# Swin block, 8 cores: value, projection and mixing matmuls on four 64x64 tiles, the mixed result in the banks of the turned probabilities, and the first stage and the last attention stage reordered

## The chip, the cores and the metric

One Trainium2 chip, all 8 of its cores, each with its own eighth of the data. Nothing is exchanged between cores. The metric is the device time of the slowest core in microseconds. Engines: PE (TensorE), ACT (ScalarE), DVE (VectorE), POOL (GpSimd) and SP (which only issues transfers here). Everything is float32.

## The reference

```python
B, H, W, C = 4, 128, 128, 48; WIN = 8; HEADS = 3; HD = 16; HID = 192
h = layernorm(x, norm1_g, norm1_b)
hw = windows of 8x8 tokens of h                     # (Bw, 64, 48)
q, k, v = split(hw @ qkv_w + qkv_b)                 # 3 heads of 16
attn = softmax(q * SCALE @ k.T + rel_pos_bias)      # 64x64 per head and window
x = x + (attn @ v) @ proj_w + proj_b
h2 = layernorm(x, norm2_g, norm2_b)
return x + gelu(h2 @ fc1_w + fc1_b) @ fc2_w + fc2_b
```

## The kernel before

**Tiling.** A core takes 4 batches (BATCHES) of 32 windows. Four windows make a unit: two windows' tokens on the 128 partitions (index a or b, 64 rows each), twice in the columns. A batch has two parts of four units, a part has two pairs (`PAIRS` = 4 pairs per batch, p = 0 to 15 over the kernel). All four compute engines run one hand-written order each, tied by semaphores, with 8 PSUM banks: `scores_ps`, `probs_t_ps` and `pair_ps` with two banks each, `mixed_ps` and `single_ps` with one each.

**The life of a pair p.** PE makes the scores (`scores`, L524, 8 matmuls of 64 rows by 64 columns by 192, on four 64x64 tiles); DVE adds the position bias and takes the row maximum (`top`, L1043, L1048); POOL subtracts the maximum (`lower`, L449); ACT takes the exponential (`exp`, L812); PE transposes the probabilities (`turn_probs`, L538, six 128x128 transposes, three for each half e of the pair); ACT copies the two halves out (`probs_t_out`, L780, one instruction per half); PE mixes the values (`mix`, L554: 12 matmuls of 128 rows, 64 columns and 34 moved columns; each waits for its own half of the copies); DVE divides by the sums (`normalise`, L1056, L1062), which lie in two further columns of the same product. A matmul of float32 is two MATMUL and two LDWEIGHTS records in the trace, a transpose is one of each.

**Around the pairs.** Per part PE projects queries and keys (`project_qk`, L501) and values (`project_v`, L510: 8 matmuls of 128x64 by 96 columns; ACT writes them out in two instructions of 64 partitions, L804, into block-diagonal `v_blocks`). After a batch's four pairs PE transposes the heads (`turn_heads`, L561) and projects them (`project_heads`, L569, 8 matmuls of 97x64 by 96 columns per half batch), DVE adds them to the residual (`add_proj`, L1083) and takes the statistics of the second norm.

**The order in the loop over batches n on PE** (L631 on), with p = 4n: scores(p), queries and keys of part 1, turn_probs(p-1), project_v(0), mix(p-1), scores(p+1), turn_heads twice, turn_probs(p), project_v(1), mix(p), scores(p+2), turn_tokens twice (L489), turn_probs(p+1), project_heads, mix(p+1), scores(p+3), queries and keys of the next batch, turn_probs(p+2), project_heads, mix(p+2). On ACT the copies of turn_probs(p+2) stand behind the copy of queries and keys (`qk_out`, L786, 1024 columns) and the last head's keys (`last_head_k`, L791).

**The last attention stage.** Behind the loop PE does three fc1 chunks of the first MLP half (L587, L593), turn_tokens2(1) (L577), turn_probs(15), mix(15), turn_heads, fc2(0) (L602), the two last project_heads, the fc1 chunks of half 1, turn_tokens2(2), and then the loop over MLP halves r = 2 to 7: turn_tokens2(r+1), fc1 of r, fc2 of r-1. DVE in this stage: add_proj, two late_stats (L960, 8 groups each), normalise(14), normalise(15), tokens2_rest(1, 1) (L1072, two instructions), add_bias(0) (L1121), add_proj, late_stats, add_proj, late_stats, add_mlp(0, 0) (L1114), tokens2_rest(2, 0), and then the loop. ACT: the Gelu of fc1 (L841), tokens2_out (L818 and L822 twice: the copies of a turned half before it can be multiplied). turn_tokens2 writes the one bank `turn2_ps`, so each waits until DVE's tokens2_rest of the half before it is done.

**The first stage.** While the input lands, PE multiplies zeros (`keep_warm`, L611: two matmuls of 512 columns before the first weights are in, one after) and then does turn_tokens (L489, 8 transposes) as soon as the first normed tokens are there.

## Time and profile before

| | us |
|---|---|
| median of 3 runs (lowest to highest) | 127.88 (127.08 to 127.96) |
| the profiled execution, its own time | 127.47 |
| span of its slowest core (core 0), first to last instruction | 125.6 |
| spans of the eight cores | 125.6, 124.1, 123.6, 124.6, 124.1, 123.2, 123.1, 124.2 |
| core 0: busy PE, DVE, ACT, POOL | 108.9, 91.8, 86.8, 73.9 |

The time of an execution is 1.87 us more than the span of its slowest core (127.47 less 125.6). A row of the timeline gives start and length in us, engine, line, operation, what is written from what, shapes, the number of instructions, and in brackets how long the engine was idle before and what it waited for. A row's length goes from the first start to the last modelled end, so the rows of PE overlap; the distance of two rows' starts is the time that the first takes.

### The profile page before, as it was taken

What the parts mean: (1) busy time and instruction counts of PE and PEld (TensorE: products, weight loads), DVE (VectorE), ACT (ScalarE), POOL (GpSimd) and SP (SyncE); (2) the same over time, 40 slices, a digit from 0 to 9 for tenths busy, and PEclk for the clock granted to TensorE, in tenths of its full rate; (3) what the DMA queues carried; (4) which work ended last, traced back from release to release, by engine and by line L of the source; (5) the groups of instructions that cost most, each with busy time, mean ns of one, the idle gap of its engine ahead of it and who ended that gap; (6) DMA issues with size and microseconds to landing.
All of it is one profiled execution on the core that took longest, in us unless ns stands there. A gap on an engine that the chain in (4) does not pass through costs nothing.

```text
span 125.6 us, 4154 instructions; the slowest of 8 cores (123.1 to 125.6 us)
## 1 busy us (share of the span) xinstructions
PE 108.9 (87%) x1682; PEld 85.9 (68%) x1682; DVE 91.8 (73%) x264; ACT 86.8 (69%) x169; POOL 73.9 (59%) x142
## 2 busy tenths in 40 slices
PE   5747797996999998999989999786973999999990
PEld 2116665873789877888877878675953788888790
DVE  5776276999879996899969799993894428566611
ACT  4023737698689989589895899789464837887710
POOL 7082718766884488655895675889998991000000
PEclk9985559999999999999999999999999599999998
DMA  4999800000000000000000000000001010121113
GB/s 96 182 291 332 317 23 0 0 5 0 0 8 0 3 5 5 0 0 5 3 0 5 5 0 0 5 0 0 5 0 63 0 36 32 63 68 63 36 35 125
DMA packets 3346, 5.70 MB, mean 45 GB/s; under 512 B 256, under 2 KB 2688, under 8 KB 3200
## 3 DMA queue, kind: packets, MB, share of 16 engines
q1 hardware_dynamic: 3328, 5.45, 14.6%
q8 instruction: 13, 0.21, 0.7%
q14 instruction: 5, 0.04, 0.1%
HBM read 3.88 MB, written 1.57 MB: 43 GB/s over the span
## 4 chain that ended last, share of the span: by engine, by line
PE 67%; ACT 11%; DVE 9%; POOL 6%; DMA 3%; issue 2%; SPq 0%; DVEq 0%; POOLq 0%; ACTq 0%
PE probs_t_ps L602 12%; PE scores_ps L524 10%; PE mixed_ps L554 8%; PE probs_t_ps L538 6%; PE single_ps L510 5%; PE pair_ps L501 4%; PE pair_ps L489 4%; PE scores_ps L593 4%; POOL lowered L449 4%; DMA x_in<-x_front 3%; PE scores_ps L587 3%; PE pair_ps L561 3%; ACT qk_t L786 2%; PE pair_ps L577 2%; PE single_ps L569 2%
## 5 line engine op out<-in xcount | busy, mean ns | idle before, releaser
L449 POOL TENSOR_TENSOR lowered<-biased,row_top 128x768 f32<-128x768 f32 x16 | 23.6, 1474 | 18.6 <-DVE row_top L1048 18.6
L1043 DVE TENSOR_TENSOR biased<-scores_ps,other_weights 128x768 f32<-128x768 f32 x16 | 15.3, 955 | 3.9 <-PE scores_ps L524 3.8
L780 ACT ACTIVATE probs_t<-probs_t_ps 128x384 f32<-128x384 f32 x32 | 13.9, 486 | 4.5 <-PE probs_t_ps L538 4.2
L812 ACT ACTIVATE probs<-lowered 128x768 f32<-128x768 f32 x16 | 13.5, 846 | 4.8 <-POOL lowered L449 4.8
L1072 DVE TENSOR_TENSOR tokens_both<-pair_ps,tokens_both 64x512 fp32r<-64x512 f32 x16 | 11.0, 689 | 7.2 <-ACT tokens_both L822 7.1
L554 PE MATMUL mixed_ps<-v_blocks,probs_t 128*64 128x34 f32 x384 | 13.7, 222 | 2.8 <-ACT probs_t L780 2.8
L602 PEld LDWEIGHTS probs_t_ps<-other_weights,hidden 128*64 128x64 f32 x384 | 14.1, 144 | 2.6 <-issue 2.6
L1048 DVE TENSOR_REDUCE row_top<-biased 128x12 f32<-128x768 f32 x16 | 15.3, 953 | 0.6
L554 PEld LDWEIGHTS mixed_ps<-v_blocks,probs_t 128*64 128x64 f32 x384 | 13.0, 138 | 3.8 <-issue 3.2
L524 PE MATMUL scores_ps<-k_blocks,qk_t 64*64 64x192 f32 x256 | 14.8, 348 | 0.6 <-DVE k_blocks L1032 0.6
L602 PE MATMUL probs_t_ps<-other_weights,hidden 128*64 128x48 f32 (+1 forms) x384 | 14.9, 238 | 0.0
L538 PE MATMUL probs_t_ps<-first_weights,probs 128*128 128x128 f32 x96 | 13.7, 278 | 1.2 <-ACT probs L812 1.2
L538 PEld LDWEIGHTS probs_t_ps<-first_weights,probs 128*128 128x128 f32 x96 | 10.5, 141 | 4.6 <-ACT probs L812 3.8
L1032 DVE TENSOR_TENSOR k_blocks<-qk_t,scores_ps 128x512 f32<-128x512 f32 x16 | 10.8, 678 | 2.5 <-ACT qk_t L869 2.5
L331 POOL TENSOR_TENSOR normed<-centred,rstd 128x384 f32<-128x384 f32 x14 | 11.5, 831 | 0.4
L524 PEld LDWEIGHTS scores_ps<-k_blocks,qk_t 64*64 64x64 f32 x256 | 8.5, 137 | 2.2 <-DVE k_blocks L1032 1.0
L1114 DVE TENSOR_TENSOR x<-probs_t_ps,x 128x384 f32<-128x384 f32 x8 | 4.4, 556 | 7.3 <-PE probs_t_ps L602 7.3
L786 ACT ACTIVATE qk_t<-pair_ps 128x1024 f32<-128x1024 f32 x7 | 7.2, 1028 | 3.8 <-PE pair_ps L501 3.8
L822 ACT ACTIVATE tokens_both<-pair_ps 64x512 fp32r<-64x512 f32 x16 | 9.4, 588 | 0.2
L501 PE MATMUL pair_ps<-tokens_t,wqkv 64*64 64x256 f32 (+1 forms) x128 | 9.3, 415 | 0.0
L841 ACT ACTIVATE hidden<-scores_ps 128x512 f32<-128x512 f32 x16 | 8.7, 601 | 0.2
L818 ACT ACTIVATE tokens_high<-pair_ps 128x512 fp32r<-128x512 f32 x8 | 4.8, 604 | 5.6 <-PE pair_ps L577 5.6
(102 smaller groups left out, 217.8 us busy)
## 6 DMA issues: line engine op xcount, KB each, us to landing
x<-x_back SPq DMA_DIRECT2D x1, 1536.0 KB, 12.6
out<-x SPq DMA_DIRECT2D x8, 192.0 KB, 2.0
x_in<-x_front SPq DMA_DIRECT2D x3, 384.0 KB, 8.1
other_weights<-other SPq DMA_DIRECT2D x1, 472.0 KB, 7.8
x_in<-x_front SPq DMA_DIRECT2D x2, 192.0 KB, 3.2
first_weights<-first SPq DMA_DIRECT2D x1, 241.5 KB, 4.3
```

What stands on the lines that cost most here:

```text
L331: return eng.tensor_tensor(target[:, :, js, :], window_tokens(source[:, :, :])[:, :, js, :], broadcast(windows(roots[:, :])[:, :, js], 3, ...
L449: pool.tensor_tensor(lowered[:, p % 2, :, :], biased[:, p % 2, :, :], broadcast(row_top[:, p % 2, :], 2, TOK), ALU.subtract).then_inc(lowe ...
L501: mm = pe.matmul(qk_of(bank)[PAD * a:PAD * a + PAD, b, m, columns], wqkv[rows, PAD * m:PAD * m + PAD], tokens_t[rows, quads, TOK * a:TOK * ...
L524: mm = pe.matmul(scores_ps[TOK * b:TOK * b + TOK, a, at:at + HEADS * TOK], qk_t[rows, part, 0, pair, b, TOK * e:TOK * e + TOK], k_blocks[r ...
L538: mm = pe.transpose(probs_t_ps[:, e, 128 * h:128 * h + 128], probs[:, p % 2, e, h, :, :].rearrange("p a t -> p (a t)"), ident)
L554: mm = pe.matmul(mixed_ps[rows, at:at + MIX], probs_t[:, e, h, rows], v_blocks[:, part, 2 * pair + e, h, b, :], start=True, stop=True)
L602: mm = pe.matmul(fc2_ps[half][rows, C2 * m + own.start:C2 * m + own.stop], hidden[:, half, chunk, 128 * m + rows.start:128 * m + rows.stop ...
L780: act.activation(turned_probs_out(e), turned_probs(e), ACT.Copy).then_inc(probs_t_ok, 1)
L812: act.activation(probs[:, p % 2, :, :, :, :].rearrange("p e h a t -> p a (e h) t"), lowered[:, p % 2, :, :].rearrange("p (a eh) t -> p a e ...
L1043: dve.tensor_tensor(biased[:, p % 2, :, :].rearrange("p (ae h) t -> p ae (h t)", h=HEADS), scores_ps[:, :, 0:2 * HEADS * TOK].rearrange("p ...
L1048: dve.tensor_reduce(row_top[:, p % 2, :], biased[:, p % 2, :, :], AX.X, ALU.max).then_inc(max_ok, 1)
L1072: return dve.tensor_tensor(tokens2_both[other, half, a, :], turn2_ps[own, :], tokens2_both[own, half, a, :].bitcast(F32), ALU.subtract)
```

## The change

**Four 64x64 tiles.** `project_v`, `mix` and `project_heads` no longer use block-diagonal operands of 128 (97) rows and two windows' columns. Each matmul is cut into two of 64 rows, one for each row half of the array, whose results go to different banks: 16 matmuls by 48 columns in project_v and project_heads, 24 by 17 columns in mix. `v_rows` has no zero blocks, so ACT's `v_out` is one instruction of 128 partitions. The new `single_ps` and the bank beside it are one tile `shared_ps`.

**Mixed in unused columns.** `mixed_ps` is no bank of its own now, but columns 384 to 485 of the two banks of `probs_t_ps`. So `turn_probs(p)` waits first until DVE has read the mixed pair before (`heads_ok` >= p, which mix waited for until now), and `mix(p)` waits for both halves of the copies before its first matmul.

**heads** get a padded layout of 64 columns per window with the ones of the bias in it; `turn_heads` transposes 128 columns (96 before); the ones are made by a memset on POOL.

**First stage.** 6, 4 and 4 short matmuls of zeros (128 columns) behind the existing one, behind turn_tokens and behind project_qk.

**Last attention stage.** On PE turn_tokens2(2) moves ahead of the last two project_heads and the fc1 chunks of half 1; on ACT the copies of turned half 2 move ahead of these chunks' Gelus; on DVE tokens2_rest(2, 0) moves ahead of the last projection's add, and the two adds become one of 768 elements with both late_stats behind it.

The diff, cut to its core:

```diff
-MIX = 2 * HD + 2
+MIX = HD + 1
-QKV = 2 * PAD + C2
+QKV = 2 * PAD + C
...
-        mixed_ps, single_ps = ps("mixed_ps"), ps("single_ps")
+        shared_ps = ps2("shared_ps")
+        mixed_ps = probs_t_ps[:, :, HEADS * 128:HEADS * 128 + 2 * HEADS * MIX]
+        single_ps = shared_ps[:, 0, :]
...
+        SHORT_TOKENS, SHORT_TURNED, SHORT_PROJECTED = 6, 4, 4
...
             pool.wait_ge(first_centred_ok, 2)
-            pool.memset(heads_t[C2:C2 + 1, :, :], 1.0).then_inc(ones_made, 1)
-            pool.wait_ge(ones_made, 1)
+            pool.memset(heads[:, :, :, :, :], 0.0).then_inc(heads_zeroed, 1)
+            pool.wait_ge(heads_zeroed, 1)
+            pool.memset(heads[:, :, :, :, C:C + 1], 1.0).then_inc(ones_made, 1)
...
             def project_v(part):
                 for u in range(UNITS):
-                    for a in range(2):
-                        rows = slice(TOK * a, TOK * a + TOK)
-                        mm = pe.matmul(single_ps[rows, C2 * u:C2 * u + C2], tokens_t[:, UNITS * part + u, rows],
-                                       wqkv[:, 2 * PAD:QKV], start=True, stop=True)
+                    for b in range(2):
+                        for a in range(2):
+                            rows, tokens = slice(PAD * b, PAD * b + PAD), slice(TOK * a, TOK * a + TOK)
+                            mm = pe.matmul(shared_ps[tokens, b, C * u:C * u + C],
+                                           tokens_t[rows, UNITS * part + u, tokens], wqkv[rows, 2 * PAD:QKV],
+                                           start=True, stop=True)
...
             def turn_probs(p):
+                wait(pe, heads_ok, p)
                 wait(pe, probs_ok, p + 1)
...
             def mix(p):
-                wait(pe, heads_ok, p)
+                wait(pe, probs_t_ok, 2 * p + 2)
                 for e in range(2):
-                    wait(pe, probs_t_ok, 2 * p + e + 1)
                     for h in range(HEADS):
                         at = MIX * (HEADS * e + h)
-                        for b in range(2):
-                            rows = slice(TOK * b, TOK * b + TOK)
-                            mm = pe.matmul(mixed_ps[rows, at:at + MIX], probs_t[:, e, h, rows],
-                                           v_blocks[:, part, 2 * pair + e, h, b, :], start=True, stop=True)
+                        for a in range(2):
+                            for b in range(2):
+                                rows, queries = slice(TOK * a, TOK * a + TOK), slice(TOK * b, TOK * b + TOK)
+                                mm = pe.matmul(mixed_ps[queries, a, at:at + MIX], probs_t[rows, e, h, queries],
+                                               v_rows[rows, part, b, 2 * pair + e, h, :], start=True, stop=True)
...
-            def project_heads(bank, half):
+            def project_heads(half, at=0):
                 for m in range(HALF):
-                    for b in range(2):
-                        rows = slice(64 * b, 64 * b + 64)
-                        mm = pe.matmul(bank[rows, C2 * m:C2 * m + C2], heads_t[:, HALF * half + m, rows], wproj,
-                                       start=True, stop=True)
+                    for a in range(2):
+                        for part in range(2):
+                            rows, tokens = slice(PAD * a, PAD * a + PAD), slice(64 * part, 64 * part + 64)
+                            mm = pe.matmul(shared_ps[tokens, a, at + C * m:at + C * m + C],
+                                           heads_t[rows, HALF * half + m, tokens], wproj[rows, :],
+                                           start=True, stop=True)
...
             keep_warm(WARM_AFTER)
+            keep_warm_short(SHORT_TOKENS)
             pe.wait_ge(first_pads, 1)
...
                 turn_tokens(half)
+            keep_warm_short(SHORT_TURNED)
...
             project_qk(pair_ps, 0, 2, 2).then_inc(qk_mm, 1)
+            keep_warm_short(SHORT_PROJECTED)
...
             wait(pe, hidden_ok, CHUNKS)
             fc2(0)
-            wait(pe, heads_t_ok, 2 * BATCHES)
-            project_heads(mixed_ps, 0)
-            project_heads(single_ps, 1)
             wait(pe, tokens2_t_ok, 2)
             wait(pe, tokens2_block_ok, 2)
+            wait(pe, normed2_ok, 3)
+            turn_tokens2(2)
+            wait(pe, heads_t_ok, 2 * BATCHES)
+            project_heads(0)
+            project_heads(1, HALF * C)
             for chunk in range(CHUNKS):
                 fc1_chunk(1, 1, chunk)
-            wait(pe, normed2_ok, 3)
-            turn_tokens2(2)
...
             heads_out(single_ps, 2 * BATCHES - 1)
+            wait(act, turned2, 3)
+            tokens2_out(0)
             for chunk in range(CHUNKS):
                 gelu(1, 1, chunk)
-            wait(act, turned2, 3)
-            tokens2_out(0)
...
             add_bias(0)
-            add_proj(BATCHES - 1, mixed_ps, 0)
+            tokens2_rest(2, 0)
+            add_last_proj()
             late_stats(BATCHES - 1, 0)
-            add_proj(BATCHES - 1, single_ps, 1)
             late_stats(BATCHES - 1, 1).then_inc(stats_ok, 1)
             dve.wait_ge(biased2_ok, 1)
             dve.wait_ge(fc2_mm, 1)
             add_mlp(0, 0)
-            tokens2_rest(2, 0)
```

## Rows read from the trace of the kernel before

**Rows 1.** The cores: span and mean granted clock, core 7.
```profile
core 7: 124.2 us, clock 0.982
```

**Rows 2.** Stages of core 0: stretch, length, busy time of each engine, PEclk.
```profile
31.00:48.00 17.00, 16.23 (x296) 13.33 (x296) 15.31 (x39) 14.45 (x29) 11.98 (x21) 1.00 0.01 3
...
94.00:97.40 3.40, 1.20 (x8) 1.08 (x9) 1.69 (x3) 1.82 (x5) 2.96 (x10) 1.00 0.17 58
97.40:100.80 3.40, 3.40 (x31) 2.55 (x31) 1.38 (x2) 2.73 (x6) 3.36 (x3) 0.50 0.00 0
```

**Rows 3.** The timeline of core 0, one steady pair, turn_probs to the next scores.
```profile
58.91 0.82 PE L538 MATMUL probs_t_ps<-first_weights,probs 128*128 128x128 f32 x6
...
59.44 0.87 ACT L780 ACTIVATE probs_t<-probs_t_ps 128x384 f32<-128x384 f32 x2
...
59.66 0.88 PE L569 MATMUL single_ps<-other_weights,heads_t 97*64 97x96 f32 x16
...
60.37 0.84 PE L554 MATMUL mixed_ps<-v_blocks,probs_t 128*64 128x34 f32 x24
...
61.14 0.88 PE L524 MATMUL scores_ps<-k_blocks,qk_t 64*64 64x192 f32 x16
```

**Rows 4.** The timeline of core 0 around the wait for qk_out on ACT.
```profile
45.08 1.04 PE L501 MATMUL pair_ps<-tokens_t,wqkv 64*64 64x256 f32 x16
...
47.66 0.85 ACT L780 ACTIVATE probs_t<-probs_t_ps 128x384 f32<-128x384 f32 x2
...
48.28 0.89 PE L554 MATMUL mixed_ps<-v_blocks,probs_t 128*64 128x34 f32 x24 [0.54 <-ACT probs_t L780]
...
49.10 0.88 PE L524 MATMUL scores_ps<-k_blocks,qk_t 64*64 64x192 f32 x16
```

**Rows 5.** The weight loads (PEld) that start from 53.06 to 53.145 us, core 0.
```profile
53.06 0.21 PEld L524 LDWEIGHTS scores_ps<-k_blocks,qk_t 64*64 64x64 f32 x8
```

**Rows 6.** The timeline of core 0, the last pair.
```profile
82.98 1.85 DVE L960 BATCH_NORM_STATS2 stats<-x 128x6 f32<-128x48 f32 x16
...
84.99 0.36 DVE L1062 TENSOR_TENSOR heads<-mixed_ps,inv_sum 128x192 f32<-128x192 f32 x1
...
85.91 0.89 PE L554 MATMUL mixed_ps<-v_blocks,probs_t 128*64 128x34 f32 x24 [0.38 <-ACT probs_t L780]
...
87.61 0.61 PE L561 MATMUL single_ps<-first_weights,heads 128*96 128x128 f32 x4 [0.81 <-DVE heads L1062]
```

**Rows 7.** The timeline of core 0, from fc2(0) to turn_tokens2(4).
```profile
88.16 1.80 PE L602 MATMUL probs_t_ps<-other_weights,hidden 128*64 128x96 f32 x48
...
93.65 0.60 ACT L818 ACTIVATE tokens_high<-pair_ps 128x512 fp32r<-128x512 f32 x1
...
94.75 1.39 DVE L1072 TENSOR_TENSOR tokens_both<-pair_ps,tokens_both 64x512 fp32r<-64x512 f32 x2 [0.44 <-ACT tokens_both L822]
...
96.20 0.66 PE L577 MATMUL pair_ps<-first_weights,normed 128*128 128x128 f32 x4 [2.65 <-DVE tokens_both L1072]
...
101.66 0.66 PE L577 MATMUL pair_ps<-first_weights,normed 128*128 128x128 f32 x4
```

**Rows 8.** Groups of instructions of the page: count, busy us, mean ns, idle before.
```profile
L1043 DVE TENSOR_TENSOR biased<-scores_ps,other_weights 128x768 f32<-128x768 f32 x16 | 15.3, 955 | 3.9 <-PE scores_ps L524 3.8
...
L1114 DVE TENSOR_TENSOR x<-probs_t_ps,x 128x384 f32<-128x384 f32 x8 | 4.4, 556 | 7.3 <-PE probs_t_ps L602 7.3
```

**Rows 9.** The timeline of PE on core 7, the first stage.
```profile
7.61 1.91 PE L611 MATMUL single_ps<-warm_zeros 128*128 128x512 f32 x2
9.38 1.57 PE L489 MATMUL pair_ps<-first_weights,normed 128*128 128x128 f32 x8
```

**Rows 10.** The timeline of PE on core 0, the first mix (clipped).
```profile
22.44 0.38 PE L554 MATMUL mixed_ps<-v_blocks,probs_t 128*64 128x34 f32 x8
```

**Rows 11.** The timeline of PE on core 2, the first mix (clipped).
```profile
20.43 0.38 PE L554 MATMUL mixed_ps<-v_blocks,probs_t 128*64 128x34 f32 x8
```

**Rows 12.** A stage of core 1, columns as in rows 2.
```profile
94.40:97.80 3.40, 1.73 (x10) 1.52 (x11) 1.38 (x2) 1.82 (x4) 2.92 (x10) 1.00 0.17 58
```

More of the change, by code:

```diff
@@ L611, in keep_warm, with keep_warm_short @@
                     pe.matmul(single_ps[:, :], warm_zeros[:, 0:128], warm_zeros[:, :], start=True, stop=True)
+            def keep_warm_short(matmuls):
+                for _ in range(matmuls):
+                    pe.matmul(single_ps[:, 0:128], warm_zeros[:, 0:128], warm_zeros[:, 0:128], start=True, stop=True)
             pe.wait_ge(warm_zeroed, 1)
@@ L616, in _ @@
             pe.wait_ge(first_weights_in, 16)
-            pe.matmul(mixed_ps[:, 0:QKV], wqkv_mix, wqkv_raw, start=True, stop=True).then_inc(wqkv_mm, 1)
+            pe.matmul(shared_ps[:, 1, 0:QKV], wqkv_mix, wqkv_raw, start=True, stop=True).then_inc(wqkv_mm, 1)
             keep_warm(WARM_AFTER)
+            keep_warm_short(SHORT_TOKENS)
             pe.wait_ge(first_pads, 1)
@@ L800, in v_out @@
                 wait(act, mixed_mm, 2 * part - 2)
-                for a in range(2):
-                    rows = slice(TOK * a, TOK * a + TOK)
-                    dst = v_blocks[rows, part % 2, :, :, :, HD * a:HD * a + HD].rearrange("p u h b d -> p (u h) b d")
-                    ins = act.activation(dst, single_ps[rows, 0:UNITS * C2].rearrange(
-                        "p (uh b d) -> p uh b d", b=2, d=HD), ACT.Copy)
-                ins.then_inc(v_ok, 1)
+                act.activation(v_rows[:, part % 2, :, :, :, 0:HD].rearrange("p b u h d -> p b (u h) d"),
+                               shared_ps[:, :, 0:UNITS * C].rearrange("p b (uh d) -> p b uh d", d=HD), ACT.Copy
+                               ).then_inc(v_ok, 1)
             def exp(p):
@@ L858, in _ @@
             act.wait_ge(wqkv_mm, 1)
-            act.activation(wqkv[:, :], mixed_ps[:, 0:QKV], ACT.Copy).then_inc(wqkv_ok, 1)
+            act.activation(wqkv[:, :], shared_ps[:, 1, 0:QKV], ACT.Copy).then_inc(wqkv_ok, 1)
             act.activation(placed_mask, k_mask, ACT.Copy).then_inc(mask_placed, 1)
@@ L961, in take_stats @@
                 return ins
-            dve.memset(v_blocks[:, :, :, :, :, :], 0.0).then_inc(v_zeroed, 1)
-            dve.wait_ge(v_zeroed, 1)
-            for a in range(2):
-                ins = dve.memset(v_blocks[TOK * a:TOK * a + TOK, :, :, :, :, MIX - 2 + a:MIX - 1 + a], 1.0)
-            ins.then_inc(v_blocks_made, 1)
+            dve.memset(v_rows[:, :, :, :, :, HD:MIX], 1.0).then_inc(v_ones_made, 1)
             for half in range(2):
@@ L1062, in normalise @@
                 dve.tensor_tensor(
-                    heads[:, part, 2 * pair:2 * pair + 2, :].rearrange("p u (h a d) -> p (u h) a d", h=HEADS, a=2),
-                    mixed[:, :, 0:2 * HD].rearrange("p uh (a d) -> p uh a d", a=2),
-                    broadcast(inv_sum[:, :, :], 3, HD), ALU.mult).then_inc(heads_ok, 1)
+                    heads[:, part, 2 * pair:2 * pair + 2, :, 0:C].rearrange("p e a (h d) -> p a e h d", h=HEADS),
+                    mixed[:, :, :, 0:HD].rearrange("p a (e h) d -> p a e h d", e=2),
+                    broadcast(inv_sum[:, :, :].rearrange("p a (e h) -> p a e h", e=2), 4, HD), ALU.mult).then_inc(heads_ok, 1)
             def tokens2_low(r, half, a):
@@ L1131, in _ @@
                 if n > 1:
-                    add_proj(n - 2, single_ps, 1)
+                    add_proj(n - 2, 1)
                 top(p)
@@ L1228, in _weights @@
     k_mask = np.where(rows[:, None] // HD == np.arange(HEADS)[None, :], SCALE, 0.0).astype(np.float32)
-    wproj = np.zeros((C2 + 1, C2), np.float32)
-    heads_in = p["proj_w"].reshape(HEADS, HD, C)
-    for a in range(2):
-        wproj[:C2, :].reshape(HEADS, 2, HD, 2, C)[:, a, :, a, :] = heads_in
-        wproj[C2, C * a:C * a + C] = p["proj_b"]
+    wproj = np.zeros((2, PAD, C), np.float32)
+    wproj[:, :C, :] = p["proj_w"]
+    wproj[:, C, :] = p["proj_b"]
     at = np.arange(WIN)
```

59 lines of the change are left out of this document (31 added, 28 removed).

## The prediction, made before the run

> **What bounds the kernel now.** I read the cores first, then the stages, the timeline of one steady pair, the chain of waits, and the timelines of the first and the last attention stage. The slowest core, core 0, spans 125.6 us; core 7 spans 124.2 [rows 1]. In the loop PE is busy 16.23 of 17 us at full clock, DVE 15.31 [rows 2]: PE sets the pace and DVE is a step behind. A steady pair shows how PE's time runs: turn_probs starts at 58.91, a projection at 59.66, the mix at 60.37, the next scores at 61.14 [rows 3]. Once per batch PE waits for ACT, whose copies stand behind qk_out: the mix at 48.28 was 0.54 late [rows 4]. The last attention stage has the largest hole: PE idles 2.65 us before 96.20, waiting for DVE's tokens2_rest, and then the clock is 0.50 for 3.4 us [rows 2, 7]. So this kernel gains from fewer PE microseconds in the loop only if nothing else is due at the same time, and from a closed hole in full.
>
> **Part 1, the four tiles in the loop.** Before, a projection takes 60.37 - 59.66 = 0.71 us and a mix 61.14 - 60.37 = 0.77 [rows 3]. The mix is 24 records on two tiles, 12 rounds; 0.77 less some 0.07 for the change of tile shape is 0.70, or 0.058 a round. That is the time of a 64-column weight load, not of 34 moved columns. After, a projection has 32 records on four tiles, 8 rounds; a mix has 48 records, again 12 rounds. What does a round of four tiles cost? No row shows four tiles with short matmuls. The nearest: eight loads on four tiles start in 0.21 - 0.13 = 0.08 us before scores [rows 5], two to each tile, the second some 0.055 behind the first. So four tiles load side by side, and a round stays at 0.058: projection 8 x 0.058 + 0.05 for the first load = 0.52 (0.19 less), mix 0.70 (0.07 less, no change of shape behind it), scores 0.05 less (its first load is hidden). By PE alone a pair is some 0.3 us shorter, 1.2 us per batch.
>
> The Trainium skill speaks against it: TensorEngine Tiling (Array Packing), section Instruction Overhead, says that each matmul carries about 60 cycles, that one moved column takes as long as 60, and that no tiling factor should come from a dimension already small. Per tile the trace agrees (0.058 us for 34 columns); if it held for the whole array it would be the first rival below.
>
> **Part 2, the wait that hides the gain.** mix(p) now waits for both copies. They start 59.44 - 58.91 = 0.53 behind turn_probs and take 0.87 [rows 3], so both are out at 1.40; with 0.09 for the release the mix can't start before 1.49 behind turn_probs. It started at 60.37 - 58.91 = 1.46 before. PE would be ready at 0.75 + 0.52 = 1.27, but idles until 1.49. Then 0.70 + 0.03 to the next scores: 2.22 against 2.23 before (61.14 - 58.91). The projection's 0.19 is lost in the wait, and what is left is 0.01 + 0.05 of scores: 0.06 a pair. Where the copies stand behind qk_out it is worse: queries and keys' matmuls start at 45.08 and both copies are out at 47.66 + 0.85 = 48.51. Before, the first half could be mixed from 48.28 and scores began at 49.10 [rows 4]; after, the mix starts at 48.51 + 0.09 = 48.60, scores at 49.33, less 0.05 inside scores: 0.18 later. Three pairs gain 0.06 and one loses 0.18: a batch is the same to 0.1 us. Over the loop I take -0.1 us (bounds -1 to +1). turn_probs' new wait, heads_ok, is met early in the loop (DVE normalises under scores). ACT gets v_out in one instruction of some 0.5 instead of two; that only lets it wait longer. The memset of heads and the ones lie on POOL before its first stage work: nothing.
>
> **Part 3, the last pair.** Here turn_probs(15)'s new wait isn't met. normalise(14) stands on DVE behind 16 statistics (82.98 + 1.85) and ends at 84.99 + 0.36 = 85.35 [rows 6], so turn_probs starts at about 85.46. Both copies are out 1.40 later, 86.87, the mix starts at 86.95 (85.91 before), ends 0.89 later at 87.84 (86.80 before), and turn_heads follows 0.81 later, as before: 88.65 instead of 87.61. That is 1.04 lost.
>
> **Part 4, the last attention stage.** Before, turn_tokens2(2) came last of PE's work, and ACT's copies of it waited for three Gelus until 93.65; DVE's rest ended 94.75 + 1.39 = 96.14, 2.49 after ACT's start, and only then could turn_tokens2(3) start [rows 7]. After: turn_heads at 88.65, fc2(0) 0.55 later, turn_tokens2(2) another 1.63 later (1.80 less the 0.17 by which such a row runs past the next one's start), 90.83; ended at 91.5; ACT and DVE 2.49: 94.05. Until then PE has the two projections (1.0) and three chunks of fc1 (1.75), to about 94.2. The hole of 2.65 is closed. But DVE is late next: behind 94.05 come the add of 768 elements (0.96 [rows 8]), 16 statistics (1.85 [rows 6]), add_mlp (0.56 [rows 8]), tokens2_rest(3) (1.39 [rows 7]), with gaps 98.9. turn_tokens2(4) starts at 98.95 with PE some 0.8 idle, and was at 101.66 [rows 7]: 2.7 us gained on cores with the slow clock there, such as core 0 and core 7; of that about 1.5 is the clock, and a core without it gains 1.2. From there PE is full and the same to the end.
>
> **Part 5, the first stage.** The short matmuls are 12, 8 and 8 records of 128 columns: 0.11 each at full clock (six 128-column records take 0.82 with the last one's end in it [rows 3]), 0.21 at half (a quarter of the 512-column record's 0.85 [rows 9]). Two cores differ by 2.0 at the first mix (22.44 on core 0, 20.43 on core 2 [rows 10, 11]), which is the clock, so a clock kept up is worth up to 2.0. But the 12 records stand before turn_tokens. Where the clock is at 1.2 GHz then, as on core 7, the existing zeros end at 7.61 + 2 x 0.85 = 9.32, right at turn_tokens' 9.38 [rows 9], and 12 more cost 1.3 (all full) to 2.6 (all half); I take 1.8, as the clock rises on the way. The later 8 and 8 lie under ACT's and DVE's work and cost 0 to 0.2. So core 0 gains some 1.5 to 2.0, core 7 loses 1.8, and the slowest core decides.
>
> **The sum.** Core 7: 124.2 - 0.1 (loop) - 2.7 (last stage, the 1.04 of part 3 within it) + 1.8 = 123.2. Core 0: 125.6 - 0.1 - 2.7 - 1.5 = 121.3. Slowest 123.2, plus the 1.9 around the span: 125.1, against the profiled execution's 127.47. That one lies 0.4 under the median of the runs, within their spread, so I don't correct for it.
>
> **The rivals.**
> (A) No core is at half clock when the 12 records come, or the weights come early enough. All cores then look like core 0: 121.3 + 1.9 = 123.2. For it: core 0 itself; against: eight cores, and one is enough.
> (B) The clock falls elsewhere. The last pair now has gaps of 0.6, 0.7 and 0.8 between 84.9 and 88.65, PE busy about 1.7 of 3.7. On core 1 a stretch with 1.73 of 3.40 kept the clock [rows 12], on core 0 one with 1.20 lost it [rows 2]. It is close: +1.5, 126.6.
> (C) Slower: PE starts one record at a time, and the 0.028 between two starts in the mix (0.70 / 24) is the array's, not a tile's. A projection is then 0.90, a mix 1.34; turn_probs to scores 0.75 + 0.90 + 1.34 = 2.99 instead of 2.23, 0.71 a pair after scores' 0.05, times 16 pairs: +11.4 on 125.1, 136.5. Against it: four tiles' loads 0.08 apart in all [rows 5]. It decides from where 48 records take 0.15 more than 0.70, 0.018 each: then the 2.4 gained is gone. The Trainium skill, TensorE: Matmul & The Clock Gate, section "Wait — 56ns, not 53.3ns?", states that starts are never closer than about 25 ns; by that this case would give an estimate of some 133.
> (D) The release of the longer wait costs 0.2 more in each pair (PE's queue refills late, DVE is at its limit too): 16 x 0.2, 128.3.
> (E) The copies start sooner than I think and PE's 0.3 a pair comes through: -4.5, 120.6.
>
> **How the numbers follow.** Forecast 0.45, A 0.14, B 0.20, C 0.08, D 0.08, E 0.05. A measurement of this kernel tells about 1% from no change; 1% faster is 126.6. Faster: 0.43 + 0.14 + 0.12 of B + 0.05 = 0.74. Same: 0.02 + 0.08 of B + 0.05 of D = 0.15. Slower: C and the rest of D, 0.11. The range takes in A at 123.2 with some more start gain and B with some of D: 122.8 to 127.6.
>
> **What would show it.** A projection of 32 records in about 0.5 and mix to scores in 0.73 (part 1; 0.9 and 1.3 would be C); an idle time of 0.2 before each mix that ACT's copy ends, and batches 16.7 to 16.8 apart (part 2); turn_probs(15) released by DVE's heads, near 85.5 on core 0's scale (part 3); turn_tokens2(3) right behind fc1, turn_tokens2(4) 0.8 late behind DVE (part 4); on some cores turn_tokens 1 to 2 us later, on others the first mix near 20.5 (part 5). Batches a microsecond shorter, or no core that starts late, would prove me wrong.

## The result, and the profile after

The changed kernel took 131.72 us, median of 4 runs (130.94 to 132.38), beside 127.61 for the kernel before: a ratio of 1.032 (95% interval 1.024 to 1.041). It is slower by 3.2%; I had forecast 125.1 us, faster, in a range of 122.8 to 127.6. The profiled execution took 130.94 us; its slowest core is now core 2. A few executions are slower as a whole, whatever the kernel (one of e6_before_short's four took 138.88 us): the medians here are over all executions, the ratios and intervals leave those out.

The cores, span and mean granted clock:

```profile
core 2: 129.0 us, clock 0.934
...
core 4: 125.7 us, clock 0.959
...
core 6: 127.3 us, clock 0.973
```

The page's slices of the slowest core, PE busy and PE's granted clock in tenths:

```profile
PE   5479957999499999699996999878599979999990
...
PEclk9967998569959999999999999999959999999999
```

Three places have a low clock inside the work: slices 7 to 9, slice 12, and slice 30 (slices 3 and 4 are the start, before PE has data). Behind the first stage the kernel before had one place of this kind on core 0, at 97.4 [rows 2] (its first stage ran at 1.2 GHz there, from 8.7 to 18.9). Here are the stretches of core 2 around the three places (length; busy time of PE, PEld, DVE, ACT, POOL with their counts; granted clock; DMA), with one steady batch between them:

```profile
17.90:21.30 3.40, 1.03 (x17) 0.67 (x18) 2.36 (x4) 1.69 (x3) 2.29 (x5) 1.00 0.00 0
21.30:24.70 3.40, 3.40 (x90) 3.07 (x91) 2.40 (x10) 1.75 (x5) 3.04 (x3) 0.50 0.01 2
24.70:28.20 3.50, 3.50 (x34) 2.81 (x30) 2.50 (x5) 1.02 (x2) 0.00 (x0) 0.51 0.02 5
31.60:35.00 3.40, 1.67 (x51) 1.20 (x44) 3.31 (x7) 2.94 (x7) 1.29 (x3) 1.00 0.00 0
35.00:38.40 3.40, 3.40 (x57) 2.55 (x51) 2.17 (x5) 0.91 (x2) 2.75 (x6) 0.50 0.01 2
42.00:59.00 17.00, 15.76 (x461) 12.70 (x460) 14.96 (x39) 12.60 (x25) 11.45 (x20) 1.00 0.02 4
...
89.60:93.00 3.40, 1.76 (x54) 1.43 (x54) 0.84 (x3) 2.80 (x7) 3.00 (x11) 1.00 0.00 0
93.00:96.40 3.40, 3.23 (x40) 2.94 (x42) 2.35 (x4) 1.49 (x3) 3.40 (x3) 0.50 0.02 5
```

Each loss has the same face: a stretch in which PE is busy for about half of the time or less (1.03, 1.67 and 1.76 of 3.40) and still has 1.00 (2.4 GHz), and behind it one in which PE is full or nearly so and has 0.50 (1.2 GHz). In the loop the clock stays at 1.00, and PE is busy 15.76 of 17 us where it was 16.23 [rows 2].

**The steady pair.** The timeline of core 2 (start, length, instruction; in brackets the idle time before it):

```profile
56.10 0.68 PE L512 MATMUL shared_ps<-wqkv,tokens_t 64*64 64x48 f32 x32
...
56.80 0.89 PE L557 MATMUL probs_t_ps<-v_rows,probs_t 64*64 64x17 f32 x48
...
57.52 0.86 PE L527 MATMUL scores_ps<-k_blocks,qk_t 64*64 64x192 f32 x16
...
59.43 0.82 PE L542 MATMUL probs_t_ps<-first_weights,probs 128*128 128x128 f32 x6
...
59.96 0.87 ACT L792 ACTIVATE probs_t<-probs_t_ps 128x384 f32<-128x384 f32 x2 [0.33 <-PE probs_t_ps L542]
...
60.18 0.68 PE L512 MATMUL shared_ps<-wqkv,tokens_t 64*64 64x48 f32 x32
...
60.88 0.24 PE L557 MATMUL probs_t_ps<-v_rows,probs_t 64*64 64x17 f32 x3
```

Mix to scores is 57.52 - 56.80 = 0.72 for 48 records; 0.73 was forecast, and 0.77 is what 24 records took [rows 3]. turn_probs to mix is 60.88 - 59.43 = 1.45 (forecast 1.49, before 1.46). A projection by itself takes 0.53 (two of them, 64 records, took 1.07 in e7_holes, below; 0.52 was forecast), so PE waits for the second copy instead. Eight pairs, mix(3) to mix(11), take 33.57 us on core 2 and took 33.52.

**The first batch.** In the third pair of a batch (p = 2, 6, 10) that wait is longest, because the two copies stand behind qk_out and k_blocks on ACT; in the first batch no projection of heads stands in the gap either. First core 2 of the kernel after, then core 2 of the kernel before at the same pair:

```profile
31.86 0.87 PE L542 MATMUL probs_t_ps<-first_weights,probs 128*128 128x128 f32 x6
...
33.47 0.85 ACT L792 ACTIVATE probs_t<-probs_t_ps 128x384 f32<-128x384 f32 x2
...
34.47 1.09 PE L557 MATMUL probs_t_ps<-v_rows,probs_t 64*64 64x17 f32 x48 [1.73 <-ACT probs_t L792]
```

```profile
27.26 0.87 PE L538 MATMUL probs_t_ps<-first_weights,probs 128*128 128x128 f32 x6
...
28.87 0.85 ACT L780 ACTIVATE probs_t<-probs_t_ps 128x384 f32<-128x384 f32 x2
...
29.48 0.89 PE L554 MATMUL mixed_ps<-v_blocks,probs_t 128*64 128x34 f32 x24 [1.35 <-ACT probs_t L780]
```

The copies start 1.61 us behind turn_probs in both. Before, the mix may start when the first copy is out, 0.61 behind its start; after, when both are, 1.00 behind it. The hole grows from 1.35 to 1.73. The stretch of the kernel before that holds it kept its clock, with PE busy 2.05 of 3.40:

```profile
26.30:29.70 3.40, 2.05 (x30) 1.33 (x31) 3.20 (x8) 2.88 (x6) 2.01 (x7) 1.00 0.00 0
```

After, the stretch has 1.67 and the clock fell behind it (31.60 to 35.00, above).

**The last pair and the last stage**, core 2:

```profile
87.50 1.84 DVE L969 BATCH_NORM_STATS2 stats<-x 128x6 f32<-128x48 f32 x16
...
89.51 0.36 DVE L1070 TENSOR_TENSOR heads<-probs_t_ps,inv_sum 128x192 f32<-128x192 f32 x1
...
89.93 0.88 PE L542 MATMUL probs_t_ps<-first_weights,probs 128*128 128x128 f32 x6 [0.54 <-DVE heads L1070]
...
91.44 0.89 PE L557 MATMUL probs_t_ps<-v_rows,probs_t 64*64 64x17 f32 x48 [0.63 <-ACT probs_t L792]
...
94.18 2.83 PE L607 MATMUL probs_t_ps<-other_weights,hidden 128*64 128x96 f32 x48
...
105.01 0.66 PE L582 MATMUL pair_ps<-first_weights,normed 128*128 128x128 f32 x4 [0.73 <-DVE tokens_both L1080]
```

turn_probs(15) is released by DVE's heads, as forecast, and mix(11) to mix(15) is 17.86 instead of 16.86. Behind it fc2(0) runs at 1.2 GHz: 2.83 for what takes 1.80 in [rows 7].

**The first stage**, PE on core 2, the zeros and the first turned tokens:

```profile
7.94 1.91 PE L616 MATMUL shared_ps<-warm_zeros 128*128 128x512 f32 x2
9.64 2.19 PE L620 MATMUL shared_ps<-warm_zeros 128*128 128x128 f32 x12
11.67 1.04 PE L490 MATMUL pair_ps<-first_weights,normed 128*128 128x128 f32 x8
```

The 12 short zeros put the first turned tokens back by 11.67 - 9.64 = 2.03 us; DVE had the first half of the tokens normed at 8.52. Over the eight cores the first turned tokens start between 8.99 and 12.30; on cores 0 (8.99) and 7 (9.65), where the zeros were done early at 2.4 GHz, they cost nothing.

### The profile page after: what moved, and what is told of

The parts are those of the page before. It is cut to its first block, busy times and chain, and to the rows that moved or that the text cites. A ratio compares the mean times of both kernels' runs of the same rounds, so it can differ in the third digit from the quotient of the medians.

```text
span 129.0 us, 5467 instructions; the slowest of 8 cores (125.7 to 129.0 us)
## 1 busy us (share of the span) xinstructions
PE 110.9 (86%) x2350; PEld 88.8 (69%) x2350; DVE 90.7 (70%) x261; ACT 83.1 (64%) x161; POOL 73.8 (57%) x143
## 3 DMA queue, kind: packets, MB, share of 16 engines
q1 hardware_dynamic: 3328, 5.40, 14.5%
HBM read 3.83 MB, written 1.57 MB: 42 GB/s over the span
## 4 chain that ended last, share of the span: by engine, by line
PE 65%; DVE 15%; ACT 8%; DMA 4%; issue 3%; POOL 1%; SPq 1%; DVEq 0%
PE probs_t_ps L557 10%; PE probs_t_ps L607 10%; PE scores_ps L527 7%; PE probs_t_ps L542 6%; PE pair_ps L502 5%; DMA first_weights<-first 4%; PE pair_ps L490 4%; PE shared_ps L512 4%; DVE stats L969 3%; ACT probs_t L792 3%; PE shared_ps L620 3%; DVE tokens_both L1080 3%; PE scores_ps L598 3%; PE pair_ps L564 2%; ACT qk_t L798 2%
## 5 line engine op out<-in xcount | busy, mean ns | idle before, releaser
L557 PE MATMUL probs_t_ps<-v_rows,probs_t 64*64 64x17 f32 x768 | 15.0, 213 | 5.0 <-ACT probs_t L792 4.7
L557 PEld LDWEIGHTS probs_t_ps<-v_rows,probs_t 64*64 64x64 f32 x768 | 13.5, 141 | 7.2 <-ACT probs_t L792 3.8
L542 PE MATMUL probs_t_ps<-first_weights,probs 128*128 128x128 f32 x96 | 14.3, 287 | 1.7 <-ACT probs L821 0.9
L542 PEld LDWEIGHTS probs_t_ps<-first_weights,probs 128*128 128x128 f32 x96 | 11.1, 146 | 5.3 <-issue 3.2
L527 PEld LDWEIGHTS scores_ps<-k_blocks,qk_t 64*64 64x64 f32 x256 | 9.2, 145 | 2.1 <-DVE k_blocks L1037 1.7
L1061 DVE RECIPROCAL inv_sum<-probs_t_ps 128x12 f32<-128x12 f32 x16 | 3.6, 228 | 9.6 <-PE probs_t_ps L557 9.6
```

What stands on the lines that cost most here:

```text
L527: mm = pe.matmul(scores_ps[TOK * b:TOK * b + TOK, a, at:at + HEADS * TOK], qk_t[rows, part, 0, pair, b, TOK * e:TOK * e + TOK], k_blocks[r ...
L542: mm = pe.transpose(probs_t_ps[:, e, 128 * h:128 * h + 128], probs[:, p % 2, e, h, :, :].rearrange("p a t -> p (a t)"), ident)
L557: mm = pe.matmul(mixed_ps[queries, a, at:at + MIX], probs_t[rows, e, h, queries], v_rows[rows, part, b, 2 * pair + e, h, :], start=True, s ...
```

## The experiments

The table gives all of them: the median (us), the ratio to the kernel before with its interval, and from the traces how long mix(0) to mix(3) took, mix(3) to mix(11), mix(11) to mix(15), and mix(15) to the end. A range is over the cores, without single ones that lie outside. Each ratio is against runs of the kernel before made beside the version (medians 127.4 to 128.0), so two versions are compared by their ratios.

```
kernel            median  ratio  interval       0-3        3-11   11-15  15-end
before            127.6                         13.1-13.4  33.52  16.86  38.2-39.7
after             131.72  1.032  1.024-1.041    14.8-17.2  33.57  17.86  37.5-37.7
e1_no_short       128.28  1.002  0.998-1.005    13.2-14.9  33.57  17.86  37.6-38.4
e2_before_last    124.92  0.975  0.968-0.981    13.08      33.52  16.86  36.3-36.5
e3_old_last       134.56  1.047  1.038-1.057    14.8-17.2  33.57  17.86  41.1-41.4
e4_fill           131.17  1.023  1.018-1.028    14.7-17.0  33.57  17.85  37.4-38.6
e6_before_short   129.02  1.012  1.007-1.018    13.1-13.8  33.52  16.86  38.2-39.8
e7_holes          125.51  0.985  0.982-0.988    13.24      33.57  17.86  36.0
e8_norm_early     127.51  1.000  0.998-1.003    14.6-14.8  33.58  17.15  36.1-37.6
e9_mix_two_tiles  130.88  1.028  1.022-1.034    13.4-15.0  34.40  18.23  36.1-38.5
e10_mix_halves    125.96  0.987  0.975-0.999    13.1-13.4  33.24  17.68  36.2-37.7
e11_holes_norm    124.83  0.982  0.976-0.988    13.23      33.58  17.54  36.0
e12_last_start    124.09  0.976  0.970-0.982    13.08      33.52  16.86  36.3
```

**The parts one by one.** First the changed kernel without the short zeros of the first stage:

```diff
-        SHORT_TOKENS, SHORT_TURNED, SHORT_PROJECTED = 6, 4, 4
+        SHORT_TOKENS, SHORT_TURNED, SHORT_PROJECTED = 0, 0, 0
```

> The changed kernel without the short zero matmuls. In the changed kernel's profile the first mix of the slowest core starts at 23.38 (22.44 on the slowest core before), because twelve 128-column records stand ahead of turn_tokens, some at half clock. Theory 1 (the short matmuls cost at the start, and the clock that falls later in the loop has another cause): the first turn_tokens come back to about 9.4 at the latest, 1 to 2 us are won at the start, the clock still falls at 20 to 36 us and near 90 on every core; about 130 us. Rival (the short matmuls keep the clock up in the loop too): without them more is lost, 132 to 133 us.

It ran at 128.28 (1.002), 3% under the changed kernel and well under the 130 that I expected: the first stage's zeros are not a side matter. The first turned tokens are back at 8.8 to 9.2 us on seven cores, and the fall near 20 us is gone (cores 0, 1 and 3 run at 1.2 GHz from 8 or 9 us until 18 or 19 instead). The fall at 30 to 33 us stays on cores 0 to 5, the one at 88 to 91 on all eight.

Then the kernel of before with the last attention stage alone reordered (the same lines are taken out further down):

```diff
+            wait(pe, tokens2_t_ok, 2)
+            wait(pe, tokens2_block_ok, 2)
+            wait(pe, normed2_ok, 3)
+            turn_tokens2(2)
             wait(pe, heads_t_ok, 2 * BATCHES)
             project_heads(mixed_ps, 0)
             project_heads(single_ps, 1)
...
+            wait(act, turned2, 3)
+            tokens2_out(0)
             for chunk in range(CHUNKS):
                 gelu(1, 1, chunk)
...
             add_bias(0)
+            tokens2_rest(2, 0)
```

> The kernel before, with only the last attention stage reordered (turn_tokens2(2), its copies and tokens2_rest(2, 0) ahead of the last projections, Gelus and adds; the adds stay two). Theory 1 (the reordering does what was forecast, 1.2 to 2.7 us a core; the clock's fall near 95 us goes with the hole): about 125.3 us, the hole of 2.65 us before turn_tokens2(3) gone, ratio to before 0.975 to 0.99. Rival (the reordering itself shifts DVE's work so that the stage is no shorter, or moves the clock's fall): 127.5 us.

124.92, a ratio of 0.975, and no core has a low clock between 18.6 us and the last 4 us. mix(15) to the end fell from 39.7 (the four cores with the low clock near 97) or 38.2 (the others) to 36.3 to 36.5: 3.3 or 1.8 us.

The opposite, the changed kernel with the old last stage (the same lines moved back):

> The changed kernel with the old order of the last attention stage on PE, ACT and DVE (the last add stays one). Theory 1: the reordering was a gain within the changed kernel too: 1.5 to 2.7 us slower than the changed kernel, about 134 us. Rival (the reordering is a part of the loss): 130 us or less.

134.56. All eight cores now have one more fall, between 100 and 103 us, where the old hole is. By the ratios the reordering is worth 1.047 - 1.032 = 1.5% in the changed kernel, from two intervals that overlap, and 2.5% in the old one. By the traces it is 3.6 us in the changed kernel (mix(15) to the end 41.1 to 41.4 against 37.5 to 37.7), the avoided fall with it.

The short zeros alone, put into the kernel of before (6 ahead of the first turned tokens, 4 behind them, 4 behind the first queries and keys; each is two records):

> The kernel before, with nothing but the 6, 4 and 4 short matmuls of zeros at the same three places. Theory 1 (the twelve records ahead of turn_tokens cost 0.8 to 1.9 us on each core whose zeros they delay, and with PE's first work at full clock and ended early the wait for the first pair's probabilities is a longer idle stretch, in which the clock falls for one or two steps): slower than before by 0.5 to 2 us, 128.5 to 130 us; the clock falls near 19 to 21 us on most cores. Rival (they are harmless by themselves and only bite together with the four tiles): 126 to 128 us.

129.02, a ratio of 1.012. The first turned tokens come between 9.35 and 11.96 us; cores 3, 4, 5 and 7 lose the clock for 3.4 us near 21 (in the kernel before, cores 5 and 6 did at 18.5). So the zeros cost 1.2% here and 3.1% in the changed kernel, where both the delay and a longer fall near 20 meet the other changes.

**What takes the clock?** The theory by now: the small matmuls give PE idle time in place of work, and the clock falls behind the stretches where that idle time is largest. The first test put work back: four zero matmuls of 128 columns on the four tiles ahead of each projection of values and of heads.

```diff
+            def fill():
+                for _ in range(FILL):
+                    for a in range(2):
+                        for b in range(2):
+                            rows, cols = slice(TOK * a, TOK * a + TOK), slice(TOK * b, TOK * b + TOK)
+                            pe.matmul(shared_ps[cols, a, 384:512], warm_zeros[rows, 0:64], warm_zeros[rows, 0:128],
+                                      start=True, stop=True)
```

> The changed kernel with four extra matmuls of zeros (64x64 by 128 columns, one on each tile, some 0.2 us in all) ahead of each project_v and project_heads, where PE otherwise waits 0.2 us for ACT's copies before the mix. They add work and take no wait away. Theory 1 (the loop's time is lost to the clock, which falls on every core between 20 and 36 us because the four-tile matmuls leave the array with less to do): the clock stays at full in the loop on most cores, 2 to 3.5 us are won, 128 to 129.5 us. Rival (the loss is in waits, or in the start): 131.5 to 133 us, the clock falls as before.

131.17: it gave back 0.4% by the medians and 0.9% by the ratios, with intervals that overlap, and the falls stay on nearly every core. By what I had set down, this is the rival's outcome. But the eight pairs are 33.57 as before, so the zeros lie in idle time, 8 records of them in each pair with a projection, and none in the two long holes: core 2 is idle for 1.73 us ahead of mix(2) as it was without them. So the run leaves the theory open; the next one put the zeros where the holes are. On top of e1_no_short, 5 short zero matmuls (10 records) in the hole of the first batch, and 2, 3 and 2 around turn_probs(15) and mix(15) (the wait for x2_ok, which guards the bank of the zeros, moves up with them):

```diff
+                    keep_warm_short(5)
...
+            wait(pe, x2_ok, 2 * BATCHES - 2)
+            keep_warm_short(2)
             turn_probs(pairs - 1)
+            keep_warm_short(3)
             mix(pairs - 1)
+            keep_warm_short(2)
```

> The changed kernel without its short matmuls at the start, but with short ones (128 columns, 0.22 us each) in the idle time of the two places at which the clock falls on all cores: five behind weights_ok in the first batch, and two, three and two around turn_probs(15) and mix(15). Theory 1 (what is left of the loss against the kernel before with only the reordering, 128.3 against 124.9, is the clock that falls because PE's idle time became longer at these two places): the clock stays at full from 32 to 36 us and from 88 to 93 us; 2 to 3 us are won, 125.3 to 126.3 us. Rival (the waits themselves are the loss): 128 us or more.

125.51, a ratio of 0.985. No core has a fall at 30 to 36 or at 88 to 93 us. Here are the two stretches of core 2, the first batch and the last pair, each with the one behind it:

```profile
27.90:31.30 3.40, 2.92 (x78) 2.68 (x80) 2.99 (x6) 2.70 (x7) 2.05 (x3) 1.00 0.02 5
31.30:34.70 3.40, 3.24 (x107) 2.39 (x102) 2.76 (x4) 2.44 (x4) 2.94 (x7) 1.00 0.01 2
84.00:87.40 3.40, 3.29 (x67) 2.92 (x68) 0.61 (x3) 2.82 (x7) 3.00 (x10) 1.00 0.00 0
87.40:90.80 3.40, 3.40 (x108) 3.01 (x110) 2.32 (x3) 1.84 (x4) 3.40 (x3) 1.00 0.02 5
```

mix(0) to mix(3) is 13.24 on seven cores instead of 14.5 to 14.9 (core 7, with 15.23, had 1.2 GHz from 18.3 to 25.2), and mix(15) to the end 36.0 instead of 37.6. The pairs take what they took (33.57 and 17.86); only the clock differs. So the idle time of PE is what took the clock in those two places: shown by adding work of no use and nothing else.

**The last pair.** normalise(14) on DVE moved ahead of the 16 statistics, on top of e1_no_short:

```diff
+            normalise(pairs - 2)
             late_stats(BATCHES - 2, 0)
             late_stats(BATCHES - 2, 1).then_inc(stats_ok, 1)
-            normalise(pairs - 2)
```

> The changed kernel without its short matmuls, with normalise(14) on DVE ahead of the sixteen statistics instead of behind them, so that turn_probs(15) need not wait for it. Theory 1 (the last pair is late by the new wait of turn_probs for DVE, 1.0 us by the forecast): turn_probs(15) starts some 0.8 us earlier, and if the shorter idle time also keeps the clock up another 1.2 us: 126 to 127.5 us. Rival (the last pair is held by ACT's exponential and table load anyway): 128.3 us.

mix(11) to mix(15) fell from 17.86 to 17.15, so 0.7 of the 1.0 us was DVE's order. In the trace the divide now comes before the statistics, and turn_probs no longer waits for it:

```profile
83.79 0.36 DVE L1070 TENSOR_TENSOR heads<-probs_t_ps,inv_sum 128x192 f32<-128x192 f32 x1
...
85.26 0.82 PE L542 MATMUL probs_t_ps<-first_weights,probs 128*128 128x128 f32 x6
...
86.77 0.89 PE L557 MATMUL probs_t_ps<-v_rows,probs_t 64*64 64x17 f32 x48 [0.69 <-ACT probs_t L792]
```

The time is the same by its ratio (1.000 against 1.002): five cores still lose the clock near 90; only cores 3, 4 and 6 kept it.

**The wait for both copies.** In each of these kernels the mix writes no bank that ACT may still be reading. To take the wait away and keep to that, half 0 of the mix must not write the bank of which ACT still reads half 1, and with four tiles each half writes both banks. So two kernels, on top of e1_no_short, go back to the 24 records on 128x64 tiles, still in the unused columns of the two banks, with half e in bank e (and with two instructions each for ACT's v_out and DVE's divide). One waits for both copies, the other for each copy ahead of its half; only this line differs:

```diff
-                wait(pe, probs_t_ok, 2 * p + 2)
                 for e in range(2):
+                    wait(pe, probs_t_ok, 2 * p + e + 1)
```

> The changed kernel without its short matmuls, with only the mixing back on two tiles of 128x64 with 34 columns (block-diagonal values, two instructions of ACT's v_out), but still in the unused columns, half e in bank e, and still waiting for both copies; DVE divides in two instructions (0.1 to 0.2 us more). Theory 1 (the idle time, which this keeps, lets the clock fall): as without it, 128 to 129 us, the clock falls at 30 to 36 us. Rival (the many small matmuls of the mixing leave the array so little to do that the clock falls): the clock stays at full there, 126 to 127 us.

> The previous kernel (mix on 128x64 tiles in unused columns, half e in bank e) with one line changed: the mix of half e waits only for the copy of half e, not for both. Theory (the wait for both copies makes the loop's spare time on TensorE longer; on 128x64 tiles the eight pairs took 34.40 us with it): mix(3) to mix(11) falls from 34.40 by 0.5 to 1.0 us, to 33.4 to 33.9, since half 0 of the mix runs while the copy of half 1 (0.4 us) is under way; the clock fall near 90 us stays on most cores because nothing at the end of the loop is filled; total ratio to before 1.01 to 1.025. Rival (the 0.84 us came from the two normalising divides in place of one and from more instructions, not from the wait): mix(3) to mix(11) stays at 34.2 or more and the ratio stays at 1.027.

With the wait for both it ran at 130.88 (1.028), slower than either outcome that I had set down. Only cores 1, 2 and 5 lose the clock between 31 and 37 us; five keep it. Here is the stretch with the hole on core 0, and the one behind it:

```profile
28.60:32.00 3.40, 1.67 (x32) 1.08 (x22) 3.31 (x7) 2.82 (x7) 1.84 (x6) 1.00 0.00 0
32.00:35.40 3.40, 3.40 (x87) 2.64 (x83) 2.81 (x7) 1.77 (x4) 2.73 (x7) 1.00 0.03 7
```

PE is busy 1.67 of 3.40 here too, where the changed kernel lost the clock on core 2. So that busy time makes a fall possible and not certain, and whether the tile shape shifts the odds stays open.

With a wait for each half: 125.96 (0.987). The same pair, p = 8, on core 6, first with the wait for both, then with one for each half:

```profile
55.88 0.82 PE L543 MATMUL probs_t_ps<-first_weights,probs 128*128 128x128 f32 x6
...
57.41 0.89 PE L557 MATMUL probs_t_ps<-v_blocks,probs_t 128*64 128x34 f32 x24
...
58.23 0.88 PE L528 MATMUL scores_ps<-k_blocks,qk_t 64*64 64x192 f32 x16
```

```profile
52.35 0.82 PE L543 MATMUL probs_t_ps<-first_weights,probs 128*128 128x128 f32 x6
...
53.71 0.89 PE L557 MATMUL probs_t_ps<-v_blocks,probs_t 128*64 128x34 f32 x24
54.54 0.88 PE L528 MATMUL scores_ps<-k_blocks,qk_t 64*64 64x192 f32 x16
```

turn_probs to mix is 1.53 in one and 1.36 in the other (2.51 and 2.13 in the pair behind qk_out, p = 10), and eight pairs 34.40 and 33.24. That is 0.145 a pair, 1.16 in eight, more than I had expected (0.5 to 1.0), and 0.28 less than the kernel before needs (33.52). My rival, the two divides, falls: they are in both kernels. Without the wait no core loses the clock in the first batch, where the hole in front of the mix is 1.35 again, and near 88 only cores 0 and 4 do. One line is worth 4% together with its clock.

The kernel with the wait for both, beside e1_no_short, prices the four tiles: eight pairs take 34.40 on two tiles and 33.57 on four. That is 0.10 a pair, and mix to scores is 58.23 - 57.41 = 0.82 for 24 records against 0.72 for 48. Not all of it need be the tiles: the 24 records took 0.77 in the kernel before [rows 3], and the divides and v_out differ too.

**Two more versions.** e7_holes with normalise(14) moved as above:

> The changed kernel without the short zero matmuls of the first stage, with short zero matmuls in the gaps of TensorE (the kernel that ran at 125.5) and with normalise(14) ahead of the last statistics on VectorE. If normalise(14) being late is what holds the last pair (turn_probs(15) waits for it), mix(11) to mix(15) falls from 17.86 to 17.1 to 17.2 as it did without the filled gaps, the clock keeps 2.4 GHz at 88 to 93 us on all cores, and the time is 124.7 to 125.0 us, ratio 0.978 to 0.980. Rival (the statistics that are now behind the divide give the time back in fc2 and the turned tokens, or the filled gap already took it): mix(11) to mix(15) 17.1 to 17.2 but mix(15) to the end 36.5 or more instead of 36.0, ratio 0.985 as without it.

124.83 (0.982). mix(11) to mix(15) is 17.54, not 17.1 to 17.2: turn_probs(15) now stands right behind the two zero matmuls ahead of it, which take 0.44, so filling that gap seems to cost about 0.4 of the 0.7 that the early divide gives.

e2_before_last with short zeros in the gaps of the first stage, none of them ahead of the turned tokens: 3 behind these, 4 behind the first queries and keys, 4 in the first batch behind the first values and 3 ahead of turn_probs(0):

> The kernel of before with the reordered last attention stage (which ran at 124.9) and with short zero matmuls in the gaps of the first stage, but none ahead of the first turned tokens: 3 behind them, 4 behind the first queries and keys, 4 ahead of each first projection and 3 ahead of the first turned probabilities. Theory (the falls of the clock in the first stage on some cores come of TensorE's idle time there, and the loss that the changed kernel has there came of the matmuls standing AHEAD of the turned tokens, where they run at half clock beside arriving weights): the first turned tokens stay at 9.0 to 9.6 us, no core has the clock at 1.2 GHz after 15 us, the first mix is at 20.2 to 20.8 us on all cores, and the time is 123.7 to 124.6 us, ratio 0.968 to 0.976. Rival (the late cores are late because their weights land late, whatever the clock): first mix still 21.5 to 22.5 on some cores, ratio 0.975 or more.

124.09 (0.976), by its ratio the same as without them (0.975). The clock is at 2.4 GHz on all cores from 13.5 us until the last 4 us, as meant, yet the first mix is at 21.0 to 22.4 us on seven cores and not at 20.2 to 20.8. On these seven the turned tokens take 1.85 to 1.94 us; on core 6 they take 1.06, and its first mix is at 19.77. Here are the tokens, the zeros behind them and the first queries and keys, on core 2 (1.2 GHz from 8.5 to 11.9) and on core 6 (2.4 GHz):

```profile
8.57 1.94 PE L489 MATMUL pair_ps<-first_weights,normed 128*128 128x128 f32 x8 [0.42 <-DVE normed L331]
10.30 1.49 PE L615 MATMUL single_ps<-warm_zeros 128*128 128x128 f32 x6
11.72 0.75 PE L501 MATMUL probs_t_ps<-tokens_t,wqkv 64*64 64x128 f32 x16
```

```profile
8.67 1.06 PE L489 MATMUL pair_ps<-first_weights,normed 128*128 128x128 f32 x8 [0.40 <-DVE normed L331]
9.57 0.83 PE L615 MATMUL single_ps<-warm_zeros 128*128 128x128 f32 x6
10.57 0.67 PE L501 MATMUL probs_t_ps<-tokens_t,wqkv 64*64 64x128 f32 x16 [0.16 <-ACT tokens_t L784]
```

From tokens to queries and keys it is 3.15 us on core 2 and 1.90 on core 6, and from there to the first mix 9.30 and 9.20. So the rival's number came (0.976), but these rows put the delay on the clock under the tokens, and at 1.2 GHz on the zeros too: on core 2 they end after ACT's copy of the tokens, which is out at 11.14, and its queries and keys wait for nothing else. On cores 3 and 7 the tokens also start late, at 9.87 and 9.71. This and e2_before_last are the fastest versions, 2.5% under the kernel before.

## Why the prediction was wrong

**Part 1, the four tiles, was right.** Mix to scores is 0.72 (0.73 forecast) and a projection 0.53 (0.52). Rival C, one record at a time (1.34), is out: 48 records in 0.72 are 15 ns from one start to the next. The Trainium skill, TensorE: Matmul & The Clock Gate, section "Wait — 56ns, not 53.3ns?", has starts never closer than about 25 ns; here the trace differs, and the measurement decides. Per tile a round of the mix costs 0.72 / 12 = 0.060 us though it moves 17 columns and no longer 34 (0.77 / 12 = 0.064 before). That agrees with the Trainium skill, TensorEngine Tiling (Array Packing), section Instruction Overhead, in that a small matmul does not get under a fixed cost, and not for the array as a whole, where four tiles pay it side by side.

**Part 2 was right on the wait and wrong on what it costs.** The mix starts 1.45 behind turn_probs (1.49 forecast), a batch the same to 0.1 us: 33.57 for eight pairs against 33.52. But I priced the idle time itself at nothing. In the first batch the hole grew from 1.35 to 1.73 and the records around it got shorter. PE's busy time in that stretch fell from 2.05 to 1.67, and the clock fell behind it on all cores but one (core 7).

**Part 3 was right:** +1.00 measured, +1.04 forecast. For 0.7 of it e8_norm_early shows the cause, the divide behind the statistics; the rest is the wait for both copies: turn_probs(15) to mix(15) is 1.51 where it was 1.20 before, and with a wait for each half (e10_mix_halves) it is 1.12.

**Part 4 was right in its working.** mix(15) to turn_tokens2(4) on core 2 is 105.01 - 91.44 = 13.57. The forecast has 98.95 - 86.95 = 12.00 for it, and the difference, 1.57, is the low clock under fc2(0) and what follows. With the clock kept (e7_holes), mix(15) to turn_tokens2(4) is 12.02 on core 2, and 24.0 from there to the end, 36.0 in all.

**Part 5 was too kind to the zeros.** The delay was 2.03 us on core 2 (1.8 forecast, 1.3 to 2.6), and the gain that I had for core 0 came too: its first mix is at 20.31 instead of 22.44. But I had priced the later zeros at 0 to 0.2 us and the clock behind them at nothing. It fell near 20 us, for 6.8 us on six of the eight cores (not on cores 4 and 6). On core 0 mix(0) to mix(3) then took 17.23 instead of 13.09, twice what it had gained.

**The sum.** Core 2 against my 123.2 for the slowest span: the first mix at 23.38 where I had 20.93 + 1.8 = 22.73, +0.65; mix(0) to mix(3) 16.63 instead of 13.08, +3.55; the clock behind the last pair, +1.57. That is 5.77 of the 5.8 us by which the span is longer (129.0).

**The step that failed** is the price of PE's idle time: the sum has no term for a clock that falls, and the forecast took the loop as -0.1 and the later zeros as 0 to 0.2. The largest part of the miss, 3.55 us, lies between mix(0) and mix(3), where the clock fell twice on core 2, near 20 and at 35. The prediction never counts PE's busy time there, though parts 1 and 2 had both effects in hand, shorter records and a later release. For the last pair rival B did see it, with PE busy 1.7 of 3.7, and called it close; it measured 1.76 of 3.40 on core 2, and the clock fell on all eight cores. B's 1.5 us was right for that place (1.57), its chance of 0.20 too low, and one place was not all. e7_holes shows the cause in two of the three places: with the holes filled the time is 125.51, though no wait is shorter.

What stays open is the third place, near 20 us. e1_no_short has no fall there, and e6_before_short has one of 3.4 us on four cores; so the zeros of the first stage make it likelier. But they are not needed for the long one: core 7 of e7_holes (18.3 to 25.2) and core 0 of e11_holes_norm (18.2 to 25.1) have 6.8 us of it without them. No run separates the zeros from the new wait there.

## What to carry to other kernels

When a change makes matmuls shorter but leaves what they wait for, the time saved turns into idle time of TensorE: after working out the waits, sum PE's busy time again in every stretch that holds a long hole, and set it beside the stretches whose clock the trace shows kept and lost. Unused columns of a bank were not free space in this kernel: PE waited for the reader of the rest of the bank, both copies instead of one. With the result laid out so that each half waits for its own copy, that was worth 0.145 us a pair, and 4% in all with its clock. Work of no use may stand in a hole; ahead of data on which the rest depends it can delay that data: the zeros of the first stage, 12 records of them ahead of the first turned tokens, cost 1.2% and 3.1%.

## What the runs showed of the hardware

- Four 64x64 tiles take records 15 ns apart: 48 of 17 columns with a weight load each in 0.72 us, at 2.4 GHz.
- A full PE does not bring the clock back at once: at 1.2 GHz in 21.30 to 24.70 PE is busy 3.40 of 3.40 with 90 records, and the next stretch is still at 0.51.
- The same program loses the clock on one core and keeps it on the next: in e1_no_short cores 6 and 7 kept it in the first batch (mix(0) to mix(3) 13.2 to 13.3) and six did not (14.5 to 14.9); in e9_mix_two_tiles five kept it. PE's busy time was 1.67 of 3.40 both on core 7 of e1_no_short, which kept it, and on core 2, which did not. The slowest core sets the time, so with eight cores a loss that may happen nearly always counts.
